# Weights of gathered rows on ScalarE, one wide near product, 128 head groups and a ring of four

### Which function is being tuned?

```python
h     = x @ w0                                        # 12500 x 128
agg0  = segment_sum(weight[:, None] * h[src], dst)    # 200000 edges onto 12500 nodes
x     = layernorm(x + relu(agg0 + b0))
agg1  = segment_sum(edge_attr, dst)
hid   = relu(concat([x, agg1], 1) @ W1.T + b1)        # 256 wide
x     = layernorm(x + hid @ W2.T + b2)
```

### What was edited?

Six things are changed.

- HEAD goes from 124 to 128, so 263 groups are gathered instead of 267, and 16 more tiles are built.
- The 0/1 matrix is no longer weighted. ScalarE waits for the gathered rows and multiplies them by the weight in place, 128x128 per quarter instead of 128x32; it does so for group i+1 at the end of slot i instead of at its beginning.
- Attributes and rows stand side by side in one buffer (`edges`), and one product per quarter with 256 columns takes the place of two with 128.
- The ring of gathered rows shrinks from five to four groups; the ring of attributes stays at four.
- The cut of the head into chunks picks, among cuts with the fewest chunks, the one whose smallest chunk is largest.
- The loads of x into SBUF are counted on five semaphores instead of one.

```diff
-HEAD = 124
+HEAD = 128
-ROWS_RING = 5
-ATTR_RING = 4
+RING = 4
...
+    chunk_first = min((chunks_of(REACH - 0.25 * k) for k in range(64)),
+                      key=lambda firsts: (len(firsts), -min(b - a for a, b in zip(firsts, firsts[1:]))))
...
-        attr_sb = sbuf("attr_sb", [P, ATTR_RING, SLOTS, D])
-        rows = sbuf("rows", [P, ROWS_RING, SLOTS, D])
+        edges = sbuf("edges", [P, RING, 2, SLOTS, D])
+        attr_sb, rows = (edges[:, :, k, :, :] for k in range(2))
-        weighted = sbuf("weighted", [P, 2, SLOTS, NEAR])
...
             def gather(i):
-                wait(pool, near_ready, i - ROWS_RING + 1)
+                wait(pool, near_ready, i - RING + 1)
...
             def weigh(i):
-                act.wait_ge(onehot_ready, i + 1)
-                for s in range(SLOTS):
-                    ins = S.activation(weighted[:, i % 2, s, :], onehot[:, i % 2, s, :], ACT.Copy,
-                                       scale=weight_s[:, i, s:s + 1])
+                tiles = [c for c in range(SLOTS) if lines(i, c)]
+                act.wait_ge(gathered[i % RING], 64 * (i // RING) + 16 * len(tiles))
+                for c in tiles:
+                    ins = S.activation(rows[:, i % RING, c, :], rows[:, i % RING, c, :], ACT.Copy,
+                                       scale=weight_s[:, i, c:c + 1])
                 ins.then_inc(weighted_ready, 1)
...
             for i in range(SLOTS_ALL):
-                if i + 1 < NS:
-                    if i + 1 == EARLY:
-                        act.wait_ge(weight_ready, SLOTS)
-                    weigh(i + 1)
                 if i < NS:
                     copy_tiles(tiles_in[i][0], min(tiles_in[i][0] + 1, tiles_in[i][1]))
                     copy_near(i)
...
                 if i - 6 in unit_at:
                     deviate(1, unit(unit_at[i - 6]))
+                if i + 1 < NS:
+                    if i + 1 == EARLY:
+                        act.wait_ge(weight_ready, SLOTS)
+                    weigh(i + 1)
...
             def near(i):
-                pe.wait_ge(attr_loaded[i % ATTR_RING], attr_count_of(i))
-                for s in range(SLOTS):
-                    T.matmul(near_ps[NEAR * s:NEAR * (s + 1), 0:D], onehot[:, b, s, :], attr_sb[:, i % ATTR_RING, s, :],
-                             start=True, stop=True)
                 a = attr_of(i)
...
+                pe.wait_ge(attr_loaded[i % RING], attr_count_of(i))
                 pe.wait_ge(weighted_ready, i + 1)
-                rows_in = sum(1 for s in range(SLOTS) if lines(i, s))
-                pe.wait_ge(gathered[i % ROWS_RING], 64 * (i // ROWS_RING) + 16 * rows_in)
                 for s in range(SLOTS):
-                    ins = T.matmul(near_ps[NEAR * s:NEAR * (s + 1), D:2 * D], weighted[:, b, s, :],
-                                   rows[:, i % ROWS_RING, s, :], start=True, stop=True)
+                    ins = T.matmul(near_ps[NEAR * s:NEAR * (s + 1), 0:2 * D], onehot[:, b, s, :],
+                                   edges[:, i % RING, :, s, :], start=True, stop=True)
                 ins.then_inc(near_ready, 1)
```

More of the change, by code:

```diff
@@ L50 @@
 X_EARLY = 5
+X_SEMS = 5
 X_SLOTS = (9, 20)
@@ L129, in home, with chunks_of @@
         return at if at < BOUND else BOUND + (at - BOUND) % RS
[L132 to L140, removed]
+    def chunks_of(reach):
+        firsts = [0]
+        for t in range(1, TILES + 1):
+            lo, hi = firsts[-1] / SLOTS, t / SLOTS
+            nodes = middle(hi) - middle(lo)
+            count = (hi - lo) * GROUP
+            slack = 4.0 * sqrt(count) * (2 * N / E) * (hi * GROUP / E) + 1.5
+            if nodes + slack > reach:
+                firsts.append(t - 1)
+        return [*firsts, TILES]
+    chunk_first = min((chunks_of(REACH - 0.25 * k) for k in range(64)),
+                      key=lambda firsts: (len(firsts), -min(b - a for a, b in zip(firsts, firsts[1:]))))
     CHUNKS = len(chunk_first) - 1
@@ L499, in build @@
         tail_zeroed = sem("tail_zeroed")
-        x_loaded = sem("x_loaded")
+        x_loaded = [sem(f"x_loaded{i}") for i in range(X_SEMS)]
         area_zeroed = sem("area_zeroed")
@@ L525, in build @@
         wide_known = sem("wide_known")
-        attr_loaded = [sem(f"attr_loaded{i}") for i in range(ATTR_RING)]
+        attr_loaded = [sem(f"attr_loaded{i}") for i in range(RING)]
         head_attr_loaded = [sem(f"head_attr_loaded{i}") for i in range(HEAD_ATTR_RING)]
-        gathered = [sem(f"gathered{i}") for i in range(ROWS_RING)]
+        gathered = [sem(f"gathered{i}") for i in range(RING)]
         onehot_ready = sem("onehot_ready")
@@ L574, in build, with wait_for_x @@
         FIRST_COLS = slice(HEAD_COLS, HEAD_COLS + EARLY * SLOTS)
[L575 to L580, removed]
+        def wait_for_x(engine, k):
+            engine.wait_ge(x_loaded[k % X_SEMS], 16 * (k // X_SEMS + 1) + (16 if k == X_PARTS - 1 else 0))
         STORES = [16 * sum(1 for u in order if set_of[u] == k) for k in range(3)]
@@ L606, in attr_count_of @@
         def attr_count_of(i):
-            return 16 * sum(attr_loads(j) for j in range(i % ATTR_RING, i + 1, ATTR_RING))
+            return 16 * sum(attr_loads(j) for j in range(i % RING, i + 1, RING))
         buffers = (s1, x1, s1[:, :, :].rearrange("p c d -> p (c d)"), hT,
@@ L621, in build @@
                         [near_ps, group_ps, chunk_ps, near_ps, group_ps])
-        assert ATTR_RING == 4 and TILE_BANKS == 4
+        assert RING == 4 and TILE_BANKS == 4
         def unit(u):
@@ L688, in load_attr @@
             def load_attr(i):
-                to, semaphore = attr_sb[:, i % ATTR_RING, :, :], attr_loaded[i % ATTR_RING]
+                to, semaphore = attr_sb[:, i % RING, :, :], attr_loaded[i % RING]
                 if i < EARLY:
@@ L705, in load_head_attr @@
                              ).then_inc(head_attr_loaded[a % HEAD_ATTR_RING], 16)
-            for i in range(ATTR_RING):
+            for i in range(RING):
                 load_attr(i)
@@ L725, in load_x @@
                 sp.dma_start(x_res[:, lo:hi, :], x[lo * P:hi * P, :].rearrange("(h p) d -> p h d", p=P)
-                             ).then_inc(x_loaded, 16)
+                             ).then_inc(x_loaded[k % X_SEMS], 16)
                 if k == X_PARTS - 1:
-                    sp.dma_start(x_res[0:LAST_ROWS, BLOCKS - 1, :], x[(BLOCKS - 1) * P:N, :]).then_inc(x_loaded, 16)
+                    sp.dma_start(x_res[0:LAST_ROWS, BLOCKS - 1, :], x[(BLOCKS - 1) * P:N, :]).then_inc(x_loaded[k % X_SEMS], 16)
             def store(u):
@@ L745, in _ @@
                         load_head_attr(a + HEAD_ATTR_RING)
-                    j = i + ATTR_RING
+                    j = i + RING
                     if j < NS:
@@ L800, in gather @@
                     if lines(i, c):
-                        pool.indirect_dma_start(rows[:, i % ROWS_RING, c, :], None, x,
+                        pool.indirect_dma_start(rows[:, i % RING, c, :], None, x,
                                                 bass.IndirectOffsetOnAxis(ap=src_s[:, i, c:c + 1], axis=0)
-                                                ).then_inc(gathered[i % ROWS_RING], 16)
+                                                ).then_inc(gathered[i % RING], 16)
             pool.wait_ge(first_src_loaded, 16)
@@ L1094, in zero_tail @@
                 at = lines(i, 2)
-                for ring, buffer in ((ATTR_RING, attr_sb), (ROWS_RING, rows)):
-                    V.memset(buffer[:, i % ring, 2:4, :], 0.0).then_inc(tail_zeroed, 1)
+                for buffer in (attr_sb, rows):
+                    V.memset(buffer[:, i % RING, 2:4, :], 0.0).then_inc(tail_zeroed, 1)
             def make_keys(k):
@@ L1282, in _ @@
                     keep_wide()
-                if i == NS - 1 - max(ROWS_RING, ATTR_RING) + 1:
-                    dve.wait_ge(near_ready, NS - min(ROWS_RING, ATTR_RING))
+                if i == NS - RING:
+                    dve.wait_ge(near_ready, NS - RING)
                     zero_tail()
@@ L1289, in _ @@
                     if unit_at[i - 1] == order[0]:
-                        dve.wait_ge(x_loaded, 16 * X_LOADS)
+                        for k in range(X_PARTS - X_SEMS, X_PARTS):
+                            wait_for_x(dve, k)
                     residual_0(unit(unit_at[i - 1]))
@@ L1650, in contract @@
                 for pair in range(lo, hi):
-                    if products_before[c] == 0 and x_loads_for(2 * pair + 2) > x_loads_for(2 * pair):
-                        pe.wait_ge(x_loaded, 16 * x_loads_for(2 * pair + 2))
+                    if products_before[c] == 0:
+                        for block in (2 * pair, 2 * pair + 1):
+                            if block % X_LOAD == 0:
+                                wait_for_x(pe, block // X_LOAD)
                     for k in range(2):
```

### Where does the old version spend its time?

The page is one execution under the profiler, slowest core; times in us unless marked ns, Lnnn a source line. Parts: engine busy times, 40 slices in busy tenths (PEclk is TensorE's granted clock), DMA queues, the critical chain, the costliest instruction groups (busy, mean ns, idle before and its releaser), DMA issues.

```text
span 1404.8 us, 42093 instructions
## 1 busy us (share of the span) xinstructions
PE 1255.4 (89%) x14312; PEld 868.7 (62%) x14312; DVE 997.0 (71%) x3458; ACT 771.8 (55%) x2349; POOL 1050.0 (75%) x1073
## 2 busy tenths in 40 slices
PE   3478799998988999999999998999999999999775
PEld 1355567665656656665666675675666677677544
DVE  5887678887865896668868675767768766775344
ACT  7935455646563565645645564565655656664332
POOL 7777777777777777777777777777777777777771
PEclk9557999999999999999999999999999999999988
DMA  6466766555555555555533433443443334344441
GB/s 203 118 189 183 208 173 170 163 159 145 163 160 153 151 164 158 163 161 157 155 110 109 109 110 105 110 113 112 109 114 105 110 108 115 106 110 118 117 113 35
DMA packets 217717, 190.86 MB, mean 136 GB/s; under 512 B 25346, under 2 KB 183024, under 8 KB 217504
## 3 DMA queue, kind: packets, MB, share of 16 engines
q1 hardware_dynamic: 181908, 116.05, 27.9%
q0 software_dynamic: 34144, 70.00, 19.4%
q10 hardware_dynamic: 1452, 2.10, 0.5%
HBM read 181.64 MB, written 6.40 MB: 134 GB/s over the span
## 4 chain that ended last, share of the span: by engine, by line
PE 40%; POOL 28%; issue 12%; DVE 9%; DMA 5%; ACT 5%; DVEq 1%; ACTq 1%
POOL rows L801 28%; PE chunk_ps L1654 11%; PE tile_ps L1639 10%; DMA rows<-in_x_dram,src_s 3%; PE near_ps L1614 3%; PE dense_ps L1678 2%; PE group_ps L1594 2%; PE near_ps L1626 2%; PE group_ps L1604 2%; PE dense_ps L1695 2%; DMA head_attr<-in_attr_dram 2%; PE dense_ps L1705 2%; DVE keys L1107 1%; DVE stats L1168 1%; DVE lanes L1103 1%
## 5 line engine op out<-in xcount | busy, mean ns | idle before, releaser
L801 POOL DMA_INDIRECT rows<-in_x_dram,src_s x1067 | 1048.8, 983 | 326.2 <-issue 318.3
L1639 PE MATMUL tile_ps<-keys,lanes 128*128 128x392 bf16 (+3 forms) x2148 | 406.1, 318 | 22.2 <-DVE keys L1107 12.2
L1394 ACT ACTIVATE big<-tile_ps 128x294 f32 (+3 forms) x716 | 311.9, 464 | 188.5 <-PE tile_ps L1639 172.5
L1369 ACT ACTIVATE weighted<-onehot,weight_s 128x32 f32<-128x32 f32 x1068 | 255.1, 310 | 199.3 <-DVE onehot L875 189.6
L1654 PE MATMUL chunk_ps<-big 128*64 128x128 f32 x4508 | 334.1, 284 | 0.0
L1103 DVE SCALAR_TENSOR_TENSOR lanes<-ramp,lane_t,parts_t 128x384 bf16<-128x384 f16 x496 | 301.6, 608 | 0.0
L1654 PEld LDWEIGHTS chunk_ps<-big 128*64 128x64 f32 x4508 | 243.1, 138 | 92.2 <-issue 91.6
L1639 PEld LDWEIGHTS tile_ps<-keys,lanes 128*128 128x128 bf16 x2148 | 193.3, 103 | 143.4 <-issue 44.1
L1128 DVE TENSOR_TENSOR area<-area,group_ps 128x128 f32 (+11 forms) x267 | 86.7, 325 | 239.0 <-PE group_ps L1604 231.0
L1378 ACT ACTIVATE staged<-near_ps 128x256 f32<-128x256 f32 (+1 forms) x267 | 114.2, 428 | 192.7 <-PE near_ps L1626 186.1
L1118 DVE TENSOR_TENSOR big<-big,tile_ps 128x98 f32 x473 | 155.1, 328 | 84.5 <-ACT big L1394 75.9
(11 more groups left out here) (206 smaller groups left out, 1026.5 us busy)
## 6 DMA issues: line engine op xcount, KB each, us to landing
attr_sb<-in_attr_dram SPq DMA_DIRECT2D x1032, 64.0 KB
head_attr<-in_attr_dram SPq DMA_DIRECT2D x124, 256.0 KB
rows<-in_x_dram,src_s POOLq DMA_INDIRECT x1067
big<-in_x_dram SPq DMA_DIRECT2D x13, 448.0 KB
out_dram<-hT SPq DMA_DIRECT2D x30, 192.0 KB
attr_sb<-in_attr_dram SPq DMA_DIRECT2D x8, 256.0 KB
plane_i<-in_dst_dram ACTq DMA_DIRECT2D x1, 780.0 KB, 7.0
plane_i<-in_src_dram SPq DMA_DIRECT2D x1, 780.0 KB, 7.2
```

What stands on the lines that cost most here:

```text
L801: pool.indirect_dma_start(rows[:, i % ROWS_RING, c, :], None, x, bass.IndirectOffsetOnAxis(ap=src_s[:, i, c:c + 1], axis=0)).then_inc(gath ...
L1369: ins = S.activation(weighted[:, i % 2, s, :], onehot[:, i % 2, s, :], ACT.Copy, scale=weight_s[:, i, s:s + 1])
L1394: S.activation(A[:, half_of[c], :, bass.ds(at + (node + skip), n - skip)], product[:, :, skip:n], ACT.Copy).then_inc(tile_copied, 1)
L1639: ins = T.matmul(tile_ps[v % TILE_BANKS][:, 0:n * BLOCKS], lanes[:, k % TILE_RING, r, :], keys[:, k % TILE_RING, node * BLOCKS:(node + n) ...
```

### What were the times without the change?

| what | before |
|---|---|
| median of 3 runs | 1404.72 us (1404.27 to 1405.18) |
| time of the profiled execution | 1406.57 us |
| span of the profiled execution | 1404.8 us |
| TensorE matmul (PE) busy | 1255.4 us, 89% |
| TensorE weight loads (PEld) busy | 868.7 us, 62% |
| VectorE (DVE) busy | 997.0 us, 71% |
| ScalarE (ACT) busy | 771.8 us, 55% |
| GpSimd (POOL) busy | 1050.0 us, 75% |
| mean granted clock, share of full speed | 0.945 |

### Did it help?

Slower: a run takes 3.4% more time than it did.

| what | before | after |
|---|---|---|
| median | 1404.57 us (1404.27 to 1405.18) | 1451.89 us (1449.77 to 1454.22) |
| ratio, 95% interval | 1 | 1.0337, 1.0319 to 1.0355 |
| span of the profiled execution | 1404.8 us | 1450.6 us |
| first and last gather start | 3.1 and 1375.9 us | 3.0 and 1420.1 us |

The kernel became 3.4% slower, where 0.97% faster was forecast. First the gather's own line of the kernel after: its instructions, and what ended GpSimd's idle time before them (us, times). It answers to the earlier trace rows.

The account below looks back on a forecast made before the run. The prediction took GpSimd's chain of gathers as the bound: 20.6 us saved gives 1384 us, plus 7 us for stalls makes 1391 us. Range: 1379 to 1411 us in eight cases of ten.

Parts of the forecast that it names:

- GpSimd bounds the kernel: Whole kernel: GpSimd's 1067 gathers, one every 1.29 us, set the time; only 6.7 us of idle put down to the near product.
- 16 gathers at 1.29 us take 20.6 us off that chain: GpSimd's chain of gathers: four groups fewer save 20.6 us, which alone gives 1384 us.
- TensorE about 20 us fuller ..., which uses most of its slack: TensorE: about 20 us more work over a stretch 20 us shorter, mostly absorbed by slack; it waited 46.0 us for rows.
- 7 us for the stalls: Charge added to 1384 us for GpSimd stopped by the ring of four and ScalarE's scaling between landing and product.
- The wider product ... return perhaps 10 to 20 us: TensorE: four near and place products fewer and the wider product with half the weight loads return 10 to 20 us.
- The start ... stay: Start of the kernel and the 29 us after the last gather: both claimed to stay unchanged.
- ScalarE ... has room: ScalarE: longer multiplication, 1.3 us per group for 0.96 us, fits, though it now stands between landing and product.
- With a ring of four, heavy slots will now stop GpSimd: Ring of gathered rows: four groups will stop GpSimd at times, where five just held; part of the 7 us charge.
- The strongest way to the other side: TensorE sets the pace; each of 263 slots loses 0.1 us against 5.14 us, giving 1411 us; no own chance given.

### Why was the prediction wrong?

The main cause of the outcome: the work that 128 head groups add to TensorE (16 more tiles, two more chunks) did not fit into TensorE's idle time but made the slots longer, so GpSimd no longer sets the pace and its 16 saved gathers bring nothing. Between the near products of groups 32 and 260 TensorE is busy 33.3 us more than before (1131.2 instead of 1097.9) and the stretch is 33.5 us longer (1197.0 instead of 1163.5). On the kernel before, with only the 128 groups and what they need, the time went to 1427.8 us, 1.2% above the 1410 us of the kernel before beside it, although 16 gathers were gone. The rest of the change costs nearly as much: with 124 groups kept, the changed kernel took 1425.8 us, 1.1% more, and of the 19.7 us that it is late at group 260 17.6 are lost by group 8. Together they make 2.4 of the 3.4%.

That TensorE's own work is the limit is shown best for the second half. There, from group 138 to 260, 67% of the chain of work that ended last is TensorE and 6% GpSimd. From group 32 to 138 44% of that chain is TensorE, 38% SyncE issuing transfers and 6% the landing of head attributes. Leaving out 200 of the 2450 chunk products took 9.4 us off the second half for 13.0 us less work, and 1.8 us off what lies before it for 10.2 us less work. So up to group 138 SyncE's queue of loads may hold the slots as much as TensorE's work does; no run separates the two.

Point by point:

- "GpSimd bounds the kernel": right. The idle time before its 1067 gathers, above 0.3 us of issue each, came to 5.2 us in the kernel before. The Trainium skill ("Perfetto Trace Analysis", section Identifying the Most-Contended Engine) names the engine with the highest occupancy, counting weight loads instead of matmuls for TensorE; of 62% (TensorE's weight loads), 71% (VectorE), 55% (ScalarE) and 75% (GpSimd) that is GpSimd, and the trace agrees.
- "16 gathers at 1.29 us take 20.6 us off that chain": right, to the number. It was paid back more than three times over: idle time of GpSimd above issue rose from 5.2 to 70.0 us. By the same section's rule GpSimd would be the limit after the change too (58, 70, 60 and 71%), and there the measurement decides otherwise: GpSimd waits 90.2 us for TensorE's near product.
- "TensorE about 20 us fuller ..., which uses most of its slack", with 7 us for the stalls: this is the step that failed, and the 7 us are the term of the sum that was mis-sized; the stalls added to GpSimd measured 64.8 us. The added work itself was forecast well: 19.2 us more busy time in tiles and 17.0 us in chunk products, 36.2 us where 30 to 47 us were forecast, and 24.7 us more for TensorE in all (1280.1 instead of 1255.4) where about 20 were. The slack was not. It was taken as the 46.0 us that TensorE waited for gathered rows over the whole kernel. In the late stretch of 950 to 1150 us it waited only 1.7 us of 200 for rows, three times:

```profile
PE tile_ps L1639 <- DVE big L1118: 3.6, 4, 1.5
PE near_ps L1626 <- DMA rows<-in_x_dram,src_s: 1.7, 3, 0.8
PE tile_ps L1639 <- DVE keys L1107: 0.8, 2, 0.6
PE tile_ps L1639 <- ACT big L1394: 0.7, 1, 0.7
```

  (TensorE's waits in the kernel before in that stretch: us in total, times, longest.) That is the emptiest of the six stretches of 200 us from 150 to 1350 us; the others have 4.9 to 9.3 us. From group 32 to 260 it is 37.0 us, 3.2% of the time, and the slots there became 2.9% longer, 5.25 instead of 5.10 us. So the waits for rows were there and were still no slack. With only the 128 groups added to the kernel before they fell from 37.0 to under 1 us, but TensorE's idle time only from 65.6 to 58.5 us. Waits for head attributes, VectorE and ScalarE took their place: 7 us of 34.1 us of added work went into idle time, and 27.0 us into the time of the kernel.
- "The wider product ... return perhaps 10 to 20 us": right as busy time, without effect on the time. TensorE got 24.7 us fuller where tiles and chunk products alone added 36.2, so 11.5 us came back. But with two products of 128 columns put back, and five buffers for the rows, the slots from group 32 to 260 took 5.24 us for 5.25.
- "The start ... stay": missed, a loss of 17 to 20 us. The scaling now waits for the rows and stands behind ScalarE's setup work of slots 0 to 9 (7.2 us in one piece in slot 0, about 2.6 us in each of the four after it). Moved ahead of that work, it gave 13 us back: 1439.05 us. With 124 groups the same loss stays to the end: GpSimd is stopped by the full ring in the start and has no slack to make up its lost gathers. With 128 it stays because the slots behind it are longer still. "ScalarE ... has room" was true of its sum (60% busy after; the multiplication takes 1.28 us per group, where 1.3 was estimated) and false of the place.
- "With a ring of four, heavy slots will now stop GpSimd": the stops came, but the ring is not their cause. With the rows in a ring of five again the kernel took 1446.6 us and GpSimd was stopped 82 times instead of 84.
- The strongest way to the other side, TensorE setting the pace in step with a shorter ring and a blocked ScalarE, was right in TensorE and came nearest, with 0.1 us per slot and 1411 us. It measured 0.15 us per slot from group 32 to 260, and the losses of the start and of slots 16 to 31 were not in it. Over all slots, gather to gather, it is 0.25 us (5.39 instead of 5.14).

What stays open: slots 16 to 31 cost 13 to 15 us more in both kernels with 128 groups and nothing with 124. x is loaded there and the first chunk is multiplied, and SyncE issues transfers nearly without a pause: all but 0.7 of 89.3 us in the kernel before, all but 5.1 of 102.3 us in the kernel after. Between 99 and 205 us TensorE waits for head attributes 14.4 us (128 groups on the kernel before) and 23.4 us (kernel after), where it was 7.1 us. But in slots 16 to 31 of the changed kernel with 124 groups it waits 15.0 us for them too, and these slots are not longer. The granted clock of one stretch of 20 us was 0.64 (180 to 200 us, 128 groups on the kernel before) instead of 0.96. With three buffers for head attributes these slots were no shorter. Which of the earlier products, the loads or the clock it is was not separated.

Of the 3.4%, one point is missing when the two ratios are added. Most of that can be the spread of the kernel before, whose seven runs beside these two took 1404.4 to 1414.0 us. In times over 1404.6 us the halves make 23.2 and 21.2 of 47.3 us, and at the near product of group 260 42.1 and 19.7 of 66.5 us. Whatever is left, 3 to 5 us, was not traced to a cause. Part of it lies from group 138 to 260, where the changed kernel takes 637.9 us and the kernel before with 128 groups 630.7: there TensorE waits 18.5 us for ScalarE's scaling in the one and under 1 us in the other.

### What carries over to other kernels?

When two engines are nearly balanced, a wait of the second for the first is not yet room for more work. Ask which wait comes next if this one goes, and read it in the very stretches that receive the work: here 37 us of waits for rows gave way, and 7 us of idle time. Look at the queue that issues the loads as well; its issues are not counted as busy, and it still stood on the chain. Where an in-order engine gets an operation that others wait for, look at what stands ahead of it in the setup slots: its mean load says nothing about them. A full ring behind a stalled producer can be a sign of a slow consumer; here, lengthening it moved the lag and hardly the time. And count instructions per product before pricing a product from a trace.

### What did the runs show of the hardware?

The issue of one load of head attributes (256 KB, unchanged in itself) on SyncE's queue took 0.33 us in the median in the kernel before and 1.43 us after. The line of the kernel before:

```profile
L704 SPq DMA_DIRECT2D head_attr<-in_attr_dram x124: 328/332/2659, 5.0 to 693.5; - x124
```

of the kernel after:

```profile
L707 SPq DMA_DIRECT2D head_attr<-in_attr_dram x128: 328/1432/2647, 4.7 to 763.9; - x128
```

of the changed kernel with 124 head groups:

```profile
L707 SPq DMA_DIRECT2D head_attr<-in_attr_dram x124: 328/331/2634, 4.8 to 709.8; - x124
```

and of the kernel before with 128:

```profile
L708 SPq DMA_DIRECT2D head_attr<-in_attr_dram x128: 326/1436/2650, 4.5 to 747.2; - x128
```

Two slots of SyncE's queue near 610 us (start, us, line and operation, count), in the kernel before:

```profile
611.06 0.33 SPq L704 DMA_DIRECT2D head_attr<-in_attr_dram  x1
611.43 2.28 SPq L697 DMA_DIRECT2D attr_sb<-in_attr_dram  x4
616.00 0.33 SPq L704 DMA_DIRECT2D head_attr<-in_attr_dram  x1
616.37 2.28 SPq L697 DMA_DIRECT2D attr_sb<-in_attr_dram  x4
```

and in the kernel after:

```profile
605.64 1.59 SPq L707 DMA_DIRECT2D head_attr<-in_attr_dram  x1
607.28 3.48 SPq L700 DMA_DIRECT2D edges<-in_attr_dram  x4
610.80 1.62 SPq L707 DMA_DIRECT2D head_attr<-in_attr_dram  x1
612.46 3.43 SPq L700 DMA_DIRECT2D edges<-in_attr_dram  x4
```

The same five transfers take 2.6 us to issue and then the queue pauses, or they take 5.1 us and it never does. Between groups 32 and 138 the queue spent 4.5 to 4.9 us of each slot issuing in all six kernels with 128 head groups, and 2.8 us in the two with 124. It goes with whether the queue has had a pause, and not with the form of the loads: in that stretch of the kernel before, 94 loads of head attributes issued after a pause (over 0.1 us) took 0.33 us in the median, and 6 issued without one 1.39 us; of the kernel after, 65 without a pause took 1.62 us. In slots 16 to 31, where the kernel before issues nearly without a pause too, its own loads took 1.41 us. So in the kernel after, the queue needs 5.1 us of a slot of 5.25 us where it issues without a pause. Whether this slowness holds TensorE up or only follows from TensorE being late was not tried.

The end of a gather's instruction is not the end of its data: the chain of waits of the kernel before has 5.74 us of transfer behind such an instruction at 112.48 us. This agrees with the Trainium skill ("Perfetto Trace Analysis", section DMA Instruction — SWDGE (GPSIMD)), by which the profiled instruction ends when its descriptors are made.
